# A third normalization's base, picked by matmuls, is instead moved by SBUF-to-SBUF transfers and copied into PSUM by ScalarE

### What is the reference?

```python
h = tok(x, W, b, gamma, beta)        # 64 clips x 14 patches of 256 values -> 64 features, then layernorm
h = h + attn(layernorm(h))           # 8 heads; sigmoid(8 * q k) in place of softmax; relu(wv @ Wo)
x = layernorm(h)                     # the third norm
gate_logits = x @ gate_w + gate_b    # 16 experts, the best two, softmax of their two logits
h1 = relu(x @ w1[e] + b1[e])         # 64 -> 128, for every expert
moe = sum(topk_w * (h1 @ w2[e] + b2[e]))
h = h + layernorm(x + moe) * gamma + beta
```

### Which lines change?

`pick` goes out of the constants. The 14 valid partitions of each clip's slot of `hc` are moved by eight transfers per half, on SP's queue, into `base`, which has 112 partitions; the load of `w2` is issued behind them. ScalarE copies `base` into the two banks (`seed`). For half 0 two small matmuls with a zero bfloat16 tile open the banks first (`clear_base`); for half 1 no matmul does. `residual` waits for `seed`. TensorE computes the scores of one tile of half 1 ahead of half 0's `residual`, and VectorE's `third_residual(0)` comes behind its three copies of `ysb` instead of ahead of them.

```diff
@@ -54,10 +54,10 @@
         tokb, tokbe = (norm[0:D, WIDE + 1 + i:WIDE + 2 + i] for i in range(2))
         tokw = sb("tokw", [2 * D, 128])
         xT = sb("xT", [128, X_AT[-1]])
-        const = sb("const", [128, 128 + T + 2 * HW + D])
-        ident, pick = const[:, 0:128], const[:, 128:128 + T]
-        centre2 = const[:, 128 + T:128 + T + 2 * HW].rearrange("p (a n) -> p a n", n=HW)
-        centre_dup = const[:, 128 + T + 2 * HW:]
+        const = sb("const", [128, 128 + 2 * HW + D])
+        ident = const[:, 0:128]
+        centre2 = const[:, 128:128 + 2 * HW].rearrange("p (a n) -> p a n", n=HW)
+        centre_dup = const[:, 128 + 2 * HW:]
         apart = sb("apart", [D + 3, 128 + N], mybir.dt.bfloat16)
         rows = sb("rows", [128, 2 * D + 2 * E + E + EP])
         ffng, ffnbe = (rows[0:T, i * D:(i + 1) * D] for i in range(2))
...
@@ -85,6 +85,7 @@
         var = sb("var", [128, 4, NT])
         rstd = sb("rstd", [128, 4, NT])
         hc = sb("hc", [128, NT, HW])
+        base = sb("base", [T, NT, HW])
         xd = sb("xd", [128, NT, 2, D])
         xff = sb("xff", [128, HALVES, TH * ROW])
         tT = sb("tT", [128, HALVES, HP, N])
...
@@ -117,6 +118,8 @@
                              "ld_gw"))
         wr_g = [sem(f"wr_g{h}") for h in range(HALVES)]
         ld_g = [[[sem(f"ld_g{h}_{i}_{c}") for c in range(len(CHUNKS))] for i in range(2)] for h in range(HALVES)]
+        ld_base = [sem(f"ld_base{h}") for h in range(HALVES)]
+        pe_clear, act_base = sem("pe_clear"), sem("act_base")
         stored = sem("stored")
 
         (pe_shift2, pe_shift, pe_wf, pe_y, pe_fold_qk, pe_fold_vo, pe_xff, pe_t, pe_s, pe_att, pe_o1, pe_hc,
...
@@ -212,6 +215,11 @@
             sp.dma_start(rows[:, :], rows_in).then_inc(ld_rows, 16)
             sp.dma_start(w1_sb[:, :, :], w1_in).then_inc(ld_w1, 16)
             sp.dma_start(gw[:, :], gate_in).then_inc(ld_gw, 16)
+            for h in range(HALVES):
+                sp.wait_ge(dve_hc, 2 * (h + 1))
+                for b in range(BT):
+                    sp.dma_start(span(base[b * P:(b + 1) * P], tiles(h)),
+                                 span(hc[b * SLOT:b * SLOT + P], tiles(h))).then_inc(ld_base[h], 16)
             sp.dma_start(w2_sb[:, :, :], w2_in).then_inc(ld_w2, 16)
 
             for h in range(HALVES):
...
@@ -333,6 +341,17 @@
                 act.wait_ge(pe_att, h + 1)
                 nc.scalar.copy(ysb[:, h, q, :, :, :].rearrange("p a c w -> p (a c w)"),
                                bank[Y_BANK[h][q]][:, 0:N]).then_inc(act_ysb, 1)
+
+            def seed(h):
+                act.wait_ge(ld_base[h], 16 * BT)
+                if h == 0:
+                    act.wait_ge(pe_clear, 1)
+                else:
+                    act.wait_ge(dve_h1b, 2 * h)
+                for i in range(2):
+                    ts = tiles(h)[i::2]
+                    last = nc.scalar.copy(attended(h, i), base[:, ts[0]:ts[-1] + 1:2, :])
+                last.then_inc(act_base, 1)
 
             def move_o(h):
                 act.wait_ge(pe_o1, h + 1)
...
@@ -389,12 +408,14 @@
             move_y(0, 0)
             move_y(0, 1)
             move_t(1, 1)
+            seed(0)
             move_o(0)
             third_squares(0)
             sigmoids(1)
             third_norm(0)
             move_xs2(0)
             move_y(1, 0)
+            seed(1)
             act.wait_ge(ld_rows, 16)
             gate_shares(0)
             move_o(1)
...
@@ -625,10 +646,10 @@
             move_o(0)
             third_moments(0)
             third_norm(0)
-            third_residual(0)
             move_y(1, 1)
             move_y(1, 2)
             move_y(1, 3)
+            third_residual(0)
             gates_start(0)
             gates_pick(0)
             gates_end(0)
...
@@ -766,12 +787,14 @@
                                       tile_position=(i * D, tp * D))
                 last.then_inc(pe_o1, 1)
 
-            def residual_base(h):
+            def clear_base():
                 for i in range(2):
-                    ts = tiles(h)[i::2]
-                    mm(attended(h, i), pick, hc[:, ts[0]:ts[-1] + 1:2, :], start=True, stop=True)
+                    last = mm(attended(0, i), idle[:, 0:T], idle[:, 0:HW].unsqueeze(1).broadcast_to([128, 2, HW]),
+                              start=True, stop=True, skip_group_check=True)
+                last.then_inc(pe_clear, 1)
 
             def residual(h):
+                pe.wait_ge(act_base, h + 1)
                 pe.wait_ge(act_oT, h + 1)
                 pe.wait_ge(dve_oT, h + 1)
                 for i in range(2):
...
@@ -892,18 +915,19 @@
             pe.wait_ge(act_t, 3)
             pe.wait_ge(dve_t, 3)
             masks(1, 0)
+            pe.wait_ge(act_ysb, 2)
+            pe.wait_ge(dve_ysb, 2)
+            clear_base()
             project(0)
-            residual_base(0)
-            residual(0)
             pe.wait_ge(act_t, 4)
             pe.wait_ge(dve_t, 4)
-            scores(1, range(0, TH // 2))
+            scores(1, range(0, 1))
+            residual(0)
+            scores(1, range(1, TH // 2))
             masks(1, 1)
             scores(1, range(TH // 2, TH))
             attend(1)
             features_first2(0)
-            pe.wait_ge(dve_h1b, 2)
-            residual_base(1)
             pe.wait_ge(ld_gw, 16)
             gate_logits(0)
             pe.wait_ge(ld_w1, 16)
...
@@ -975,11 +999,8 @@
                               + [v[n][:, None] for n in ("tok_b", "tok_beta")], axis=1)
     norm_in = _np.tile(norm_in, (2, 1))
     tokw_in = v["tok_W"].reshape(D, 2, C).transpose(1, 0, 2).reshape(2 * D, C)
-    pick = _np.zeros((BT, SLOT, BT, P), f4)
-    for b in range(BT):
-        pick[b, :P, b, :] = _np.eye(P, dtype=f4)
     centre2 = _np.kron(_np.eye(2, dtype=f4), _np.concatenate([nothing, centre, mean], axis=1))
-    const_in = _np.concatenate([_np.eye(128, dtype=f4), pick.reshape(ROW, T), centre2, _np.tile(centre, (2, 1))], axis=1)
+    const_in = _np.concatenate([_np.eye(128, dtype=f4), centre2, _np.tile(centre, (2, 1))], axis=1)
     b2_pairs = v["ffn_b2"].reshape(EP, 2 * D).T
     rows_in = _np.concatenate(
         [spread_rows(v[n]) for n in ("ffn_gamma", "ffn_beta", "ffn_gate_b")]
```

### Where does the old version spend its time?

One profiled execution on the slowest core, in us unless ns is written; L12 is line 12 of the kernel. 1 busy time (PEld: TensorE's weight loads), 2 busy tenths in 40 slices (PEclk: granted clock), 3 DMA queues, 4 the chain that ended last, 5 costly groups with the idle time before them and its releaser, 6 DMA issues.

```text
span 66.6 us, 1772 instructions
## 1 busy us (share of the span) xinstructions
PE 60.1 (90%) x648; PEld 33.7 (51%) x648; DVE 38.5 (58%) x138; ACT 38.0 (57%) x118; POOL 27.1 (41%) x35
## 2 busy tenths in 40 slices
PE   4999998998889999999989999999999999997800
PEld 1269896846559755976346234424246332334700
DVE  0224477962591429995370992657070999649560
ACT  0460777576380487137893479193939968480620
POOL 2000568380000060000593029989977297676000
PEclk9999999999999999999999999999999999999999
DMA  0899990000000000000039978105799700300011
GB/s 0 224 323 306 390 361 20 10 0 5 0 0 10 5 10 0 0 10 0 17 78 280 224 245 241 52 26 171 249 265 215 161 26 0 69 0 0 0 33 36
DMA packets 3875, 6.76 MB, mean 102 GB/s; under 512 B 1494, under 2 KB 2716, under 8 KB 3868
## 3 DMA queue, kind: packets, MB, share of 16 engines
q1 hardware_dynamic: 2796, 4.97, 25.7%
q0 software_dynamic: 224, 0.92, 5.5%
q10 hardware_dynamic: 848, 0.77, 3.9%
HBM read 6.37 MB, written 0.29 MB: 100 GB/s over the span
## 4 chain that ended last, share of the span: by engine, by line
PE 39%; POOL 25%; DVE 12%; issue 9%; ACT 9%; POOLq 2%; DVEq 0%
POOL acc L261 17%; PE bank L811 7%; POOL rstd L245 6%; PE bank L764 5%; PE bank L675 4%; PE bank L820 4%; ACT junk L278 3%; PE bank L794 3%; PE bank L772 2%; DVE part L551 2%; ACT twice L306 2%; POOLq L44 2%; PE bank L786 2%; PE bank L684 2%; DVE ysb L491 2%
## 5 line engine op out<-in xcount | busy, mean ns | idle before, releaser
L364 ACT ACTIVATE h1e<-bank,rows 128x448 f32<-128x448 f32 x32 | 17.9, 634 | 6.7 <-PE bank L811 6.7
L245 POOL TENSOR_TENSOR rstd<-var,mhalf 128x2 f32<-128x2 f32 (+1 forms) x11 | 8.7, 797 | 26.5 <-DVE var L469 18.0
L261 POOL TENSOR_TENSOR acc<-acc,part 128x448 f32<-128x448 f32 x12 | 13.6, 1135 | 2.9 <-DVE part L551 1.8
L811 PE MATMUL bank<-xs,w_sb 64*128 64x448 f32 x64 | 14.6, 568 | 0.0
L820 PE MATMUL bank<-h1e,w_sb 128*64 128x448 f32 x60 | 13.0, 553 | 0.0
L551 DVE SCALAR_TENSOR_TENSOR part<-bank,rows,gbc 128x448 f32<-128x448 f32 (+1 forms) x15 | 9.4, 648 | 6.1 <-PE bank L820 5.3
L811 PEld LDWEIGHTS bank<-xs,w_sb 64*128 64x128 f32 x64 | 5.4, 185 | 7.4 <-issue 6.9
L820 PEld LDWEIGHTS bank<-h1e,w_sb 128*64 128x64 f32 x60 | 3.6, 135 | 6.8 <-ACT h1e L364 4.2
L684 PE MATMUL bank<-wf,xT 128*128 128x130 f32 x32 | 4.1, 281 | 0.0
L684 PEld LDWEIGHTS bank<-wf,xT 128*128 128x128 f32 x32 | 3.8, 191 | 0.3 <-DVE wf L591 0.3
L716 PE MATMUL bank<-xff,a_w 64*128 64x224 f32 x32 | 3.8, 367 | 0.1
(11 more groups left out here) (98 smaller groups left out, 84.3 us busy)
## 6 DMA issues: line engine op xcount, KB each, us to landing
gbc<-gates_dram SPq DMA_DIRECT2D x3, 448.0 KB, 7.4
w_sb<-in_w_dram SPq DMA_DIRECT2D x2, 512.0 KB, 6.2
gbc<-gates_dram SPq DMA_DIRECT2D x6, 112.0 KB, 2.8
gbc<-gates_dram SPq DMA_DIRECT2D x3, 224.0 KB, 4.2
gbc<-gates_dram POOLq DMA_DIRECT2D x1, 448.0 KB, 8.2
vo_w<-in_vo_dram SPq DMA_DIRECT2D x1, 384.0 KB, 5.4
xT<-in_x_dram SPq DMA_DIRECT2D x1, 260.0 KB, 5.0
qk_w<-in_qk_dram ACTq DMA_DIRECT2D x1, 256.0 KB, 5.2
```

Of the source, the lines that this page charges most:

```text
L245: nc.gpsimd.tensor_tensor(rstd[r, n, at], var[r, n, at], mhalf[r, at], ALU.pow).then_inc(pool_rstd, 1)
L261: nc.gpsimd.tensor_tensor(acc[:, h, :], acc[:, h, :], part[:, k % 3, :], ALU.add).then_inc(pool_acc, 1)
L364: nc.scalar.activation(h1e[:, k % 3, i, :], bank[Z_BANK[k % 2][i]][:, 0:N], ACT.Relu, bias=b12T[:, 2 * p + i:2 * p + i + 1]).then_inc(act_ ...
L811: mm(bank[Z_BANK[k % 2][i]][:, 0:N], w1_sb[r, p, :], xs2[r, h * N:(h + 1) * N], start=True, stop=True).then_inc(pe_z, 1)
```

### What were the times without the change?

| what | value |
|---|---|
| measured time, median of 3 runs | 68.67 us (68.66 to 70.38) |
| the profiled execution: its time | 68.7 us |
| the profiled execution: its span | 66.6 us |
| granted TensorE clock | 0.998 of full speed |
| busy: PE, DVE, ACT, POOL | 90%, 58%, 57%, 41% of the span |
| the chain that ended last, by engine | PE 39%, POOL 25%, DVE 12%, issue 9%, ACT 9% |
| that chain, its POOL sums of line 261 | 17% |
| the four base matmul instructions of half 0 | start at 21.40 us |
| the four base matmul instructions of half 1 | start at 25.96 us |
| the gate logits of half 0 on TensorE | start at 26.59 us |
| the copies of `ysb` of half 1 on VectorE | three, from 25.82 us |
| load of `w2` (512 KB): median time to land, with `w1` | 6.2 us |

### Did it help?

Slower: a run takes 2.2% more time than it did.

| | before | after |
|---|---|---|
| times that the comparison uses | 68.66, 68.67, 68.68 us | 70.19, 70.22 us |
| ratio of these | | 1.0223, 95% interval 1.0194 to 1.0253 |
| median of all five runs | 68.68 us | 71.95 us |
| mean granted TensorE clock of a run | 0.998 (profiled) | 0.956 to 0.976 in all five |

The other runs of both kernels (70.33 and 70.38 us before, 71.95 to 72.34 after) took 1.7 to 2.1 us longer for a reason apart from the change: in the one of them that has a trace (the kernel after, 72.33 us) the first sixteen embedding matmul instructions took 3.81 us in place of 2.03. The rows of the kernel after are from a second profile of it, without that loss: 69.96 us, span 67.9 us, against 68.7 and 66.6 before.

A forecast was written before the change was run, and what follows sets the result against it. TensorE was taken as nearly full, but the chain ending last as passing through other engines, from projection and `oT` to logits and gates. Adding 0 in half 0 and +0.1 in half 1 gave 68.8 us, range 68.2 to 69.5.

The forecast's parts named there:

- base matmuls taken off TensorE are only a saving: Both halves on TensorE: the change removes two blocks of base matmuls, 0.70 us each; half 0's only covers the making of `oT`.
- the removal of half 1's block of 0.70 us: Half 1: logits can begin about 0.2 us earlier, then `xs2` limits them, and the projection begins earlier with them.
- half 0's gate transposes to be released by the gates: Half 0's transposes started at 30.29 us, released by the gates; perhaps 0.2 of the gates' 0.3 us delay is slack.
- late transfers of `base`: Rival in half 0: the residual would wait for `base`, giving over 70 us; no separate chance, slower by over 2% had 0.06.
- Half 0: predicted unchanged within 0.1 us: Half 0's statistics come at the same time, give or take 0.1 us, the residual otherwise ending near 22.6 us.
- The two zero matmuls ahead of the projection: Half 0, ahead of the projection on TensorE: they push everything behind them by an estimated 0.15 us.
- VectorE's new order: VectorE makes `h1b`, 0.87 us, behind its `ysb` copies; `lg` starts near 27.9 instead of 27.59, half 0's gates 0.3 late.
- The transfers: predicted free: SP's queue: 16 transfers cost 0.4 to 0.6 us each to issue; `w2` lands before 27 us, wanted at 32.93; no cost.

### Why was the prediction wrong?

**What was predicted and what came.** 68.8 us with a range of 68.2 to 69.5 was forecast, no difference worth naming; 70.2 us was measured, 1.022 times the kernel before. The main cause is that TensorE's granted clock falls to half (1.2 GHz) for 3.4 us while it computes half 1's projection and the first expert matmuls. It falls after TensorE has been left idle for 0.58 us ahead of half 0's gate logits, where half 1's base matmuls stood before.

**The failed step: base matmuls taken off TensorE are only a saving.** The forecast counted the removal of half 1's block of 0.70 us as 0.2 us gained for the gate logits, because TensorE then waits for `xs2`, and it had no term for what idle time does to the clock. Even the gain was smaller: without the zero matmuls, where the `ysb` copies of half 0 start within 0.01 us of those before, the logits start at 26.54 us in place of 26.59. The block had stood in TensorE's wait almost whole. What cost the time is the term that was missing. Before, TensorE was busy for 1.94 of the 2 us from 25 to 27 us and the clock stayed full; after, for 1.16 us, and from about 27.6 us the clock is at half. Half 1's projection takes 3.11 us in place of 1.76, and the two matmuls behind it 1.29 us in place of 1.02: 1.62 us more. The forecast also took half 0's gate transposes to be released by the gates. They were ready at 30.00 us before (29.73 + 0.27) and at 29.93 after, but their transposes began at 30.29 and 31.59, behind TensorE's first-layer matmuls, so its longer work was passed on in full. And the one way to over 70 us that the forecast named, late transfers of `base`, isn't what happened: ScalarE's copies out of `base` for half 0 were done at 20.25 us, and the residual that needs them starts at 21.86.

**That the missing work brings the fall** is shown by taking it away. The kernel before with only half 1's base matmuls left out (half 1's third norm then lacks the residual stream) took 70.25 and 70.26 us and lost the clock in the same place (0.53 from 28 to 31 us, the projection 2.76 us). Three of its four runs have mean clocks of 0.957 to 0.960, the fourth 0.984, which can't be assigned; the kernel before has 0.989 to 0.998 in fourteen runs. So neither the transfers nor ScalarE's copies nor the new order is needed for the fall. Putting work back shows less. The kernel after with two matmuls of no use in that place took 68.85 us at a clock of 0.995 (projection 1.76 us) and kept it in a second run at 0.993, but a third has 0.955 and the fourth 0.983; with everything as in that kernel but those two matmuls the fastest run took 70.45 us, and the four have clocks of 0.955 to 0.984. So work in the gap can keep the clock and doesn't secure it, and four runs are too few to say how often it does.

**It is an edge, not a rule of this gap.** Without the zero matmuls the kernel after kept its clock at 68.39 us with the same idle time of 0.58 us, and has a clock of 0.959 in another of its four runs. With VectorE's old order added one program ran in 68.88 us with a clock of 0.998 and in 70.32 with 0.959. TensorE was busy for 3.06 us from 24 to 28 us in the trace that kept the clock, and for 2.98, 3.06 and 3.10 us in three that lost it, so busy time there doesn't tell them apart. Nor is the fall tied to one instruction: in those three traces it came 0.84, 0.22 and 0.59 us after the start of half 1's projection. The kernel after lost it in nine runs of nine, the kernel before in none of the runs whose clock is on record. What puts the one always over the edge and the others sometimes stays open. The Trainium skill's page "TensorE: Matmul & The Clock Gate", section "What's actually happening", has a mechanism by which it can differ between runs: activity is counted in a period that runs freely and isn't started by the kernel. The two results of one program agree with that; its phase against the kernel can't be set here.

**Half 0: predicted unchanged within 0.1 us, measured 0.2 us later.** The forecast saw rightly that half 0's base matmuls hid behind the making of `oT`, so that taking them away gains nothing: without the zero matmuls the residual starts at 21.93 us, before at 21.95. The two zero matmuls ahead of the projection were sized at 0.15 us. Counted from the start of half 0's `ysb` copies, the projection begins at 1.52 us (19.60 - 18.08) in place of 1.30 (19.70 - 18.40), 0.22 us later, and the residual 3.78 in place of 3.55 us. Without the zero matmuls the kernel took 68.39 us, 0.28 less than the kernel before. That kernel leaves out work that the result needs, so 0.28 us is more than the idea could give at full clock.

**VectorE's new order: predicted 0.3 us late for half 0's gates, measured almost nothing of its own.** Counted in the same way `lg`, the gate logits read by VectorE, starts at 9.44 us in place of 9.19, of which the zero matmuls have 0.22. Without the zero matmuls it starts at 27.60 us in the new order and at 27.52 in the old. What the order gave is an earlier projection of half 1, for which the `ysb` copies are ready sooner: in the same two kernels it starts at 27.40 us and at 27.64, and with half 1's base matmuls left out of the kernel before, in the old order, at 27.61, where it was 27.64.

**The ledger** from the `ysb` copies to the gate transposes, which start at 13.51 us (31.59 - 18.08) in place of 11.89 (30.29 - 18.40): zero matmuls +0.22, projection drawn forward by VectorE's order -0.22 (it starts at 9.24 us in both kernels), projection at the low clock +1.35, the two matmuls behind it +0.27, which adds up to the 1.62 measured. The copies themselves start 0.32 us earlier in this trace of the kernel after, which leaves 1.30, for 69.96 - 68.7 = 1.3 us of the two executions. The medians that the comparison uses differ by 70.2 - 68.67 = 1.5 us.

**The transfers: predicted free, and free.** An issue of one of the sixteen took SP 0.75 us (median), not 0.4 to 0.6, and so `w2` was issued at 22.10 us in place of the forecast 17 to 20. The second layer, which needs it, starts at 34.23 us, and TensorE has no wait for that transfer in the trace.

### What carries over to other kernels?

Before work is taken off TensorE, look at what ends the wait that remains: work that sits in a wait costs nothing, and it may be what holds the clock. Compare the rows of the granted clock whenever a kernel with less TensorE work comes out slower, and look for a matmul group with an unchanged count and a longer time. A kernel near the edge can have two times, as the one of 68.88 and 70.32 us; a single run can show either.

### What did the runs show that was not expected?

- An idle time of 0.58 us in a kernel whose TensorE is busy for 89% of the span preceded a fall of the clock to 1.2 GHz, which cost 1.62 us. With two float32 matmuls in it, of 0.70 us together, whose output is overwritten, the clock stayed full in two runs of four, one of them of 68.85 us.
- The same program ran in 68.88 and in 70.32 us, at mean clocks of 0.998 and 0.959.
- Opening two banks with two bfloat16 matmuls of zeros delays the next group by 0.22 us; their own row has 0.29 us.
